# Weight tiles 64 bytes farther apart, the values' weights 32 bytes on

### What is the reference?

```python
# B=4, T=512, C=512; attention: 16 heads of 128, segments of 128; H = 2048
x = x + attn(bi_wkv(x, side, side, w, u, cond))
#   q, k, v = x @ Wq, x @ Wk, x @ Wv              (512 -> 2048 each)
#   att = beta * sigma(q) @ mem / (sigma(q) @ z) + (1 - beta) * softmax(q k') @ v
#   delta = v - sigma(k) @ mem / (sigma(k) @ z);  mem += sigma(k)' @ delta;  out = att @ Wo
...
#   hidden = fwht(silu(x @ W1.T) * (x @ W3.T));  out = hidden @ W2.T
```

### Which lines change?

The twelve ring tiles get 1040 elements a partition instead of 1024 (4160 bytes instead of 4096). `ring(i)` gives the 1024 elements from element 8 on for a group of values, from element 0 on for the others. `omb`, 1 KB a partition, moves from the attention's tiles into half of `pad`. Everything behind the ring begins 768 bytes later, up to the place where `omb` was, and 256 bytes earlier after it.

```diff
-        wh = [sb(ctx, f"wh{i}", [P, 1024], F32R) for i in range(NRING)]
-        wl = [sb(ctx, f"wl{i}", [P, 1024], F32R) for i in range(NRING)]
+        wh = [sb(ctx, f"wh{i}", [P, 1040], F32R) for i in range(NRING)]
+        wl = [sb(ctx, f"wl{i}", [P, 1040], F32R) for i in range(NRING)]
...
-        sb(ctx, "pad", [P, 512])
+        sb(ctx, "pad", [P, 256])
+        omb = sb(ctx, "omb", [P, 256])
...
-        omb = sb(one, "omb", [P, 256])
...
         def ring(i):
-            return wh[SLOT[i]], wl[SLOT[i]]
+
+            begin = 8 if STREAM[i][0] == "v" else 0
+            return wh[SLOT[i]][:, begin:begin + 1024], wl[SLOT[i]][:, begin:begin + 1024]
```

### What does the profiler show before the change?

One profiled execution on the slowest core, in us unless ns is written; L12 is line 12 of the kernel. 1 busy time (PEld: TensorE's weight loads), 2 busy tenths in 40 slices (PEclk: granted clock), 3 DMA queues, 4 the chain that ended last, 5 costly groups with the idle time before them and its releaser, 6 DMA issues.

```text
span 1630.6 us, 26835 instructions
## 1 busy us (share of the span) xinstructions
PE 1575.3 (97%) x9648; PEld 1393.8 (85%) x9648; DVE 1155.9 (71%) x2682; ACT 743.8 (46%) x1627; POOL 560.1 (34%) x408
## 2 busy tenths in 40 slices
PE   3799999999999999999999999999999999999999
PEld 2598989989999999999998989888888888888887
DVE  8888978887888878888765773656888883333333
ACT  3566556535635625536445553553544432222221
POOL 1565566332232122231102000234655453433331
PEclk9899999999999999999999999999999999999999
DMA  5355676595483475474377457238213214211101
GB/s 177 128 205 196 201 277 210 193 364 178 149 290 131 154 273 193 144 270 151 145 283 271 156 188 278 85 129 281 65 53 97 58 33 151 68 54 39 52 13 52
DMA packets 111251, 262.29 MB, mean 161 GB/s; under 512 B 11408, under 2 KB 36368, under 8 KB 110224
## 3 DMA queue, kind: packets, MB, share of 16 engines
q1 hardware_dynamic: 90528, 227.54, 39.6%
q10 hardware_dynamic: 20592, 33.04, 6.4%
HBM read 212.29 MB, written 48.25 MB: 160 GB/s over the span
## 4 chain that ended last, share of the span: by engine, by line
PE 82%; DVE 9%; issue 3%; ACT 2%; DMA 2%; ACTq 1%; SPq 0%; POOL 0%; DVEq 0%; POOLq 0%
PE psG L540 15%; PE psG L542 15%; PE psG L541 15%; PE psX L541 3%; PE psX L542 3%; PE psX L540 3%; PE psX L695 3%; PE psX L650 3%; PE psZ L676 3%; PE psZ L667 2%; PE psZ L675 2%; PE psZ L542 2%; PE psY L542 2%; PE psZ L541 2%; PE psZ L540 2%
## 5 line engine op out<-in xcount | busy, mean ns | idle before, releaser
L1716 POOL TENSOR_TENSOR wl<-stage,wh 128x512 fp32r<-128x512 f32 x160 | 226.4, 1438 | 170.7 <-ACT wh L1310 169.4
L540 PE MATMUL psG<-yh,wh 128*128 128x512 f32 x632 | 257.9, 408 | 5.7 <-ACT v L1493 3.3
L542 PE MATMUL psG<-yh,wl 128*128 128x512 f32 x632 | 247.5, 392 | 0.0
L541 PE MATMUL psG<-yl,wh 128*128 128x512 f32 x632 | 247.0, 391 | 0.0
L1781 POOL TENSOR_TENSOR vs<-v,omb 128x512 f32<-128x512 f32 x64 | 97.3, 1541 | 274.7 <-PE psX L695 272.3
L1788 POOL TENSOR_TENSOR hl<-sg,hh 128x512 fp32r<-128x512 f32 x64 | 86.7, 1354 | 221.3 <-ACT hh L1559 221.3
L540 PE MATMUL psG<-ah,wh 128*128 128x256 f32 x512 | 144.7, 283 | 1.1 <-DVE wl L1011 1.1
L542 PE MATMUL psG<-ah,wl 128*128 128x256 f32 x512 | 143.0, 279 | 0.0
L541 PE MATMUL psG<-al,wh 128*128 128x256 f32 x512 | 143.0, 279 | 0.0
L540 PEld LDWEIGHTS psG<-yh,wh 128*128 128x128 f32 x632 | 119.4, 189 | 27.5 <-issue 4.5
L540 PE MATMUL psG<-wh,yh 128*128 128x256 f32 x480 | 141.7, 295 | 0.0
(11 more groups left out here) (209 smaller groups left out, 4198.2 us busy)
## 6 DMA issues: line engine op xcount, KB each, us to landing
wh<-high_o SPq DMA_DIRECT2D x52, 512.0 KB, 3.7
wl<-low_o SPq DMA_DIRECT2D x52, 512.0 KB, 4.9
stage<-in_w SPq DMA_DIRECT2D x64, 256.0 KB, 4.1
wh<-high_k SPq DMA_DIRECT2D x23, 512.0 KB, 3.6
wl<-low_k SPq DMA_DIRECT2D x23, 512.0 KB, 5.0
wh<-high_q SPq DMA_DIRECT2D x23, 512.0 KB, 4.0
wl<-low_q SPq DMA_DIRECT2D x23, 512.0 KB, 5.5
wh<-high_v SPq DMA_DIRECT2D x22, 512.0 KB, 4.1
```

What stands on the lines that cost most here:

```text
L540: e.matmul(out, lh, rh, start=first, stop=False, skip_group_check=check)
L541: e.matmul(out, lh, rl, start=False, stop=False, skip_group_check=check)
L542: return e.matmul(out, ll, rh, start=False, stop=last, skip_group_check=check)
L1716: e.tensor_tensor(lo, raw, hi, ALU.subtract).then_inc(p_wl, 1)
```

### How long did it take before?

| | before |
|---|---|
| median of 3 runs | 1631.17 us (1630.76 to 1634.66) |
| the profiled execution: its own time / its span | 1632.86 us / 1630.6 us |
| PE busy / weight loads (PEld) busy | 1575.3 us (97%) / 1393.8 us (85%) |
| DVE / ACT / POOL busy | 1155.9 / 743.8 / 560.1 us |
| granted TensorE clock, mean | 0.997 |
| PE's share of the chain that ended last | 82% |
| `psG<-wh,yh`, `psG<-wl,yh`, `psG<-wh,yl`, the values | 141.7 + 135.7 + 135.7 us, x480 each |
| longest wait of PE, at the start (oys, L567) | 29.7 us |

### Faster or slower?

Slower: a run takes 0.79% more time than it did.

The changed kernel took 1645.10 us (median of 4 runs, 1644.60 to 1646.81), the one before in the same runs 1630.97 us. The ratio is 1.0079, 95% interval 1.0064 to 1.0095: slower by about 14 us. The profiled execution has a span of 1642.9 us against 1630.6.

A forecast was written before the change was run, and what follows sets the result against it. The prediction took TensorE, busy 97% of the span, to bound the kernel. Its only gain, 4.6 us from the values' products, gave 1631.2 - 4.6 = 1626.6 us; it predicted 1626.5 us, range 1619.5 to 1632.5.

The forecast's parts named there:

- TensorE sets the end: Whole kernel: TensorE, busy 97% of the span, sets the end, so only the distance between product starts counts.
- The values gain 3.2 ns: Products for the values: weights shifted 32 bytes give them the output products' pitch, 3.2 ns on each of 1,440, 4.6 us.
- The collision with the weight load: In SBUF: moving stream and load of the next stationary tile collide, depending on both addresses' places within 64 bytes.
- Every tile stays on a multiple of 64 bytes: k, q and feed-forward products: weights still begin at 0, tiles at multiples of 64 bytes, so no gain was given.
- The rival: The 3,792 products of 512 columns: place within 128 bytes or more matters, 2 ns each, 7.6 us, giving 1634.2; chance 0.11.
- Other engines, the transfers and the row vector: GpSimd, ScalarE and transfers may write shifted tiles slightly slower, but TensorE hardly waits; the row vector's move costs nothing.

### Why was the prediction wrong?

The forecast was 1626.5 us, from 1631.2; the changed kernel took 1645.1 us, ratio 1.0079 (1.0064 to 1.0095). The main cause: with 64 bytes more from one weight tile to the next, nine of the twelve no longer lay where they had lain modulo 256 bytes against the tiles of their moving operands, and the low tile of each pair came to lie 128 bytes off the high one. That stretched the distance between the starts of all kinds of products with stationary weights by 2 to 5 ns. With this spacing alone and no shift of the values' weights the kernel took 1645.57 us, ratio 1.0073 (1.0059 to 1.0087).

In the points, the values, k and q and the output projection are products of the attention, the up products those with W1 and W3 (the first 48 of them are counted with k and q) and the down products those with W2. The down products take their moving operand from two tiles in turn, `hh0` and `hh1`.

Point by point:

- **TensorE sets the end, and the distance between starts is what counts.** Right. PE was 14.7 us busier with the same 9,648 products, its waits did not grow, and the starts account for 12.2 of the span's 12.3 us.
- **The values gain 3.2 ns on each of 1,440 products, 4.6 us, from the 32 bytes.** Right in direction and nearly in size when the 32 bytes act alone: in the old layout, with a fourth of the values' weights read from other columns and the same count of products, they gave a ratio of 0.9975 (0.9966 to 0.9984). The forecast took 3.2 ns from one burst; over all bursts it was 2.5 (119.4 to 116.9), 3.6 us. The collision with the weight load that was to explain it was not shown. In the change the 32 bytes added nothing that can be told: the spacing alone already brought the values to 117.8 ns, and with the 32 bytes it was 118.1.
- **Every tile stays on a multiple of 64 bytes, so the k, q and feed-forward products get nothing.** This is the step that failed, and the output products were put at nothing without a word. The place within 64 bytes was taken for all that matters, because one pair of kinds that differed by 32 bytes had been compared. The places within 256 bytes count. In bursts the up products went from 226.9 to 231.8 ns, k and q from 228.9 to 231.8, the down products from 229.9 to 232.3, the output products from 116.7 to 119.0. Summed with their breaks that is 6.8 + 3.1 + 1.9 + 3.5 = 15.3 us, against 1.9 us back from the values and 1.2 from the rest.
- **The rival, that the place within 128 bytes or more matters too.** It is what happened. It was named with 2 ns on each product of 512 columns (k, q, up and down) and 1634.2 us; these lost up to 4.9 ns and the output products, which the rival left out, 2.3. Its chance of 0.11 was far too low, and the range ended 12.6 us short. The trace of before held the number: down products with `hh1`, whose tile lay 128 bytes off the weights modulo 256, stood 232.9 ns apart, those with `hh0`, at the same place, 226.3. The forecast quoted 389 against 391 ns, medians of durations, and the 391 stands for both tiles of the down products, where 6.6 ns between the two halves shows as 2. The median of a mixture hid it.
- **Other engines, the transfers and the row vector cost nothing.** Right. ScalarE and GpSimd were busy 744.0 and 561.2 us after, 743.8 and 560.1 before, and TensorE's waits for them did not grow. With the same 768 bytes added in gaps of 256 bytes, and the row vector moved, the kernel took 0.9998 (0.9988 to 1.0008) of the time before.

What was shown of the places of the tiles to each other: with the ring of weight tiles moved by 128 bytes against everything else the kernel took 1.0064 (1.0049 to 1.0079), the up products stood 233.2 ns apart, and the down products swapped (`hh1` 227.5, `hh0` 233.3). With everything moved by the same 128 bytes it took 0.9995 (0.9985 to 1.0005). A product's own two tiles are not the whole of it: in the changed kernel, up products whose two tiles still lay at the same place modulo 256, with the same weight tile loaded for the product behind, started 230.6 ns ahead of it (mean of 64), not 226.8.

What stays open is which reads collide, and whether any do. That the load of the next weights meets the stream of the moving operand is a guess: for it speaks that the values' weight loads went from 192 to 188 ns when their place changed, against it that no load of the down products took over 188 ns in the kernel before, though half of these products stood 6.6 ns farther apart. No run separated the place of the weights to their moving operand from that of a pair's low tile to its high tile, which the 64-byte steps changed together. Nor was it settled why the values, with weights moving and 256 columns, are slowest, of the places measured, at a whole multiple of 256 bytes, at which the 512-column products are fastest, nor why k and q lost only half of what the up products lost to the 128 bytes.

The Trainium skill, TensorE: Matmul & The Clock Gate, section "Back-to-back issue gap", gives N / 2.4 + 2.5 ns as the gap of an isolated product at the full clock, which makes an estimate of 215.8 ns for 512 columns, and about 131 ns a product for a sustained stream of weight loads and products of 512 columns. The traces here agree with neither: 226.9 ns in the up products of the kernel before and 233.2 with the ring moved by 128 bytes, at a granted clock of 1.00. The Trainium skill, SBUF — State Buffer, section "Terms", says that DMA engines reach SBUF by ports of their own and cannot conflict with the engines. The trace of before agrees as far as it goes: TensorE did 880 products in 200 us with 81 GB/s of traffic, and 880 in the next 200 us with 37 GB/s.

### What carries over to other kernels?

Where TensorE runs without waits, the byte addresses of its two operands are part of the time: read the distance between starts by tile, and compute each tile's base modulo 256 bytes before padding or moving one. A pad that shifts many tiles changes relations that nobody meant to change, so give it in multiples of 256 bytes, as the gaps here that cost nothing, and test the one wanted offset by itself. Before saying that a group "stays as it is", look for two tiles inside it that already lie differently, and compare them apart, not by a median over both.

### What did the runs show of the hardware?

- A product of 512 float32r columns with a fresh weight load before it, in the up and down groups, took 226.3 to 227.5 ns from start to start with the moving and all weight tiles at the same place modulo 256, and 232.9 to 233.3 with the moving tile 128 bytes off: 2.8%, with no wait and no longer weight load (188 ns at the median in both) to mark it. The engine shows as 97% busy in either case. For k and q it was 228.9 and 232.2 ns.
- Products of 256 columns have another preference. With the weights moving they stood 119.4 ns apart with both tiles at the same place modulo 256, 116.9 with the weights 32 bytes on, and 118.9 with them 128 bytes on; their weight loads took 192 ns in the first case and 188 in the second. With the weights stationary they stood 116.7 apart with the moving tile 32 bytes on and 118.1 with it 160 bytes on.
- When the low weight tile lay 128 bytes off the high one modulo 256, up products whose own two tiles lay at the same place modulo 256 slowed too, from 226.8 to 230.6 ns. Which of the tiles around them did it was not separated.
- Gaps of 256 bytes and a move of everything by 128 bytes changed nothing: 0.9998 and 0.9995 of the time before.
